# Twelve quads of every pass multiplied with the batch on partitions and summed by ScalarE; turned blocks moved in right behind their way out

### What is the reference?

```python
e = jnp.stack([tbl_0[ids[:, 0]], ..., tbl_31[ids[:, 31]]], axis=1)   # (1024, 32, 64)
rows, cols = np.triu_indices(32, k=1)                                # 496 pairs of fields
p, q = e[:, rows, :], e[:, cols, :]
pij = jnp.einsum('bpe,dpe,bpd->bp', p, kernel, q)                    # kernel (64, 496, 64), float32
z = pij @ W.T + b                                                    # W (256, 496)
h = jnp.concatenate([z, dense_ctx], axis=1)                          # dense_ctx (1024, 16)
h = jnp.maximum(h @ W_top1 + b_top1, 0.0)                            # (272, 512)
h = jnp.maximum(h @ W_top2 + b_top2, 0.0)                            # (512, 256)
y = h @ W_top3                                                       # (1024, 1)
```

### What does the change do?

Steps of the blocks 4 to 15 whose other fields are 0 to 3 (24 of the 124 steps, twelve quads) become "B" steps. They leave their place and are put, four at a time, at six places of the pass. For a B macro the operands change sides: 128 rows of the batch of `xt` are stationary and 256 columns of the kernel's weights move, so that the product has the batch on partitions. VectorE multiplies it by the gathered rows as they are (`xb`, untransposed), into one of two buffers `bprod`. No `sel` matmul follows; ScalarE sums each run of 64 columns with an activation that has an accumulator output, 16 of them for a macro, at most four behind each macro of its program. The sums (`b_sums`) are turned into `acc` by 4 or 8 matmuls against the identity in the last quarter of the pass. VectorE waits for the summing of a B macro two before. The blocks 0 and 1 get buffers of their own (7 + 4 instead of 8), their two tiles are turned one by one, and `mixed` is built at most 4 macros ahead, where it was 6. On the DMA queue of SyncE a block of one tile is moved in one block behind its way out as before, and a block of two tiles right behind it.

```diff
+B_FIRST = 4
+B_PLACES = (2, 5, 8, 11, 15, 21)
+B_FIELDS = 4
...
         for m in range(n - n % 2):
-            steps.append(("R", m, n, (2 * n, (2 * m, 2 * m + 1)), (2 * n + 1, (2 * m, 2 * m + 1))))
+            other = n >= B_FIRST and 2 * m < B_FIELDS
+            (b_steps if other else steps).append(
+                ("B" if other else "R", m, n, (2 * n, (2 * m, 2 * m + 1)), (2 * n + 1, (2 * m, 2 * m + 1))))
...
+    for u in range(len(steps) // 4 + 1):
+        for b, place in enumerate(B_PLACES):
+            if place == u:
+                out += b_steps[4 * b:4 * b + 4]
...
-    at = max(first - (6 if p else 1), PLACE[p * BLOCKS + 4 * w + 3], MIX_USES[n - 2][3] + 1 if n > 1 else 0)
+    at = max(first - (4 if p else 1), PLACE[p * BLOCKS + 4 * w + 3], MIX_USES[n - 2][3] + 1 if n > 1 else 0)
...
+B_RATE = 4
+B_PARTS_AT, parts = {}, []
+for i in range(NM):
+    B_PARTS_AT[i], parts = parts[:B_RATE], parts[B_RATE:]
+    parts += [(i, part) for part in range(16 if is_b(i) else 0)]
...
             for b in range(TURNED, NB):
                 move_out(b)
-                if b > TURNED:
-                    move_in(b - 1)
-                if (b - 1) % BLOCKS == BLOCKS - 1:
-                    load_dense((b - 1) // BLOCKS - 1)
+                behind = int(tiles_in(b) == 1)
+                if b - behind >= TURNED and tiles_in(b - behind) == tiles_in(b):
+                    move_in(b - behind)
+                if b % BLOCKS == 0 and b // BLOCKS >= 2:
+                    load_dense(b // BLOCKS - 2)
...
-                for s in range(k):
+                for j in range(2 if is_b(i) else 0):
+
+                    s, at = (first, P * j) if k == 2 else (first + 2 * j, 0)
+                    for h in range(2):
+                        mm = pe.matmul(t_ps[:, i % TBUFS, h, 256 * j:256 * (j + 1)],
+                                       xt[64 * h:64 * h + 64, STEPS[s][2], XT_AT[p] + at:XT_AT[p] + at + P],
+                                       kres[64 * h:64 * h + 64, s * P:(s + 2) * P], start=True, stop=True)
+                for s in range(0 if is_b(i) else k):
...
+                if g in QUARTER_END and q == QUARTERS - 1:
+                    pe.wait_ge(b_summed, b_macros_until(p))
+                    tiles = rows // P
+                    for t in range(tiles):
+                        for col in range(4):
+                            mm = pe.matmul(acc[32 * col:32 * col + 32, 0:rows], b_sums[:, p % 2, t, 32 * col:32 * col + 32],
+                                           wide[:, P * (1 - t):P * (1 - t) + rows],
+                                           start=(t == 0 and not GROUPS[g]), stop=(t == tiles - 1))
...
+                if is_b(i):
+                    if i == min(b for b in B_MACROS if MACROS[b][0] == p):
+                        for b in range(p * BLOCKS, p * BLOCKS + B_BLOCKS):
+                            dve.wait_ge(block_in[SLOT[b]], landed(b))
+                    dve.wait_ge(t_ready, i + 1)
+                    n = B_NUMBER[i]
+                    if n >= BPRODS:
+                        dve.wait_ge(b_summed, n - BPRODS + 1)
+                    to, t = (x.rearrange("p h (j c) -> p (h j) c", j=k // 2)
+                             for x in (bprod[:, n % BPRODS, :, :], t_ps[:, i % TBUFS, :, :]))
+                    nc.vector.tensor_tensor(to, t, factors(i, 0, k), ALU.mult).then_inc(prod_ready, 1)
+                    return
...
+            def sum_b(i, part):
+
+                p, first, k = MACROS[i]
+                n = B_NUMBER[i]
+                h, j, m, half = part // 8, part // 4 % 2, part // 2 % 2, part % 2
+                s, t = (first + m, j) if k == 2 else (first + 2 * j + m, 0)
+                row = pij_row(s, h, half) % P
...
+                x = bprod[:, n % BPRODS, h, 256 * j + 128 * m + 64 * half:256 * j + 128 * m + 64 * half + 64]
+                last = nc.scalar.activation(x, x, ACT.Copy, accum_out=b_sums[:, p % 2, t, row:row + 1])
+                if part == 15:
+                    last.then_inc(b_summed, 1)
...
             for i in range(NM):
...
+                for b, part in B_PARTS_AT.get(i, ()):
+                    sum_b(b, part)
```

More of the change, by code:

```diff
@@ L25 @@
 HALVES = BATCH // HALF
+B_FIRST = 4
+B_PLACES = (2, 5, 8, 11, 15, 21)
+B_FIELDS = 4
 def steps_of_a_pass():
-    steps = []
+    steps, b_steps = [], []
     def extra(kind, w):
@@ L54, in steps_of_a_pass @@
             steps += [extra("Y", n // 4 - 1), extra("Z", n // 4 - 1)]
-    return steps + [extra("Y", 3), extra("Z", 3)]
-STEPS = steps_of_a_pass()
+    steps += [extra("Y", 3), extra("Z", 3)]
+    assert len(b_steps) == 4 * len(B_PLACES)
+    out, quads = [], []
+    for u in range(len(steps) // 4 + 1):
+        for b, place in enumerate(B_PLACES):
+            if place == u:
+                out += b_steps[4 * b:4 * b + 4]
+                quads += [len(steps) // 2 + 2 * b, len(steps) // 2 + 2 * b + 1]
+        out += steps[4 * u:4 * u + 4]
+        quads += [2 * u, 2 * u + 1][:len(steps[4 * u:4 * u + 4]) // 2]
+    return out, quads
+STEPS, QUADS = steps_of_a_pass()
 NSTEPS = len(STEPS)
-assert NSTEPS == FIELDS * (FIELDS - 1) // 8
+assert NSTEPS == FIELDS * (FIELDS - 1) // 8 and sorted(QUADS) == list(range(NSTEPS // 2))
 MACROS = [(p, s, HALF // PASS_ROWS[p]) for p in range(NPASS) for s in range(0, NSTEPS, HALF // PASS_ROWS[p])]
@@ L70, with is_b, last_macro, b_macros_until @@
 QUARTERS = 4
-Q_STEPS = 32
+Q_QUADS = 16
 GROUP = 4
 LAG = TBUFS
+def is_b(i):
+    return STEPS[MACROS[i][1]][0] == "B"
+B_MACROS = [i for i in range(NM) if is_b(i)]
+B_NUMBER = {i: b for b, i in enumerate(B_MACROS)}
+SUM_MACROS = [i for i in range(NM) if not is_b(i)]
+SUM_NUMBER = {i: n for n, i in enumerate(SUM_MACROS)}
+BPRODS = 2
 def quarter_of(i):
     p, s, _ = MACROS[i]
-    return p, s // Q_STEPS
+    return p, QUADS[s // 2] // Q_QUADS
+def last_macro(p):
+    return max(i for i in range(NM) if MACROS[i][0] == p)
+def b_macros_until(p):
+    return sum(1 for i in B_MACROS if MACROS[i][0] <= p)
 def groups():
     out = []
-    for _, members in itertools.groupby(range(NM), quarter_of):
+    for key, members in itertools.groupby(SUM_MACROS, quarter_of):
         members = list(members)
@@ L88, in groups, with slot_of @@
         cuts = [len(members) * k // n for k in range(n + 1)]
-        out += [members[a:b] for a, b in zip(cuts, cuts[1:])]
+        out += [(key, members[a:b]) for a, b in zip(cuts, cuts[1:])]
+        if key[1] == QUARTERS - 2 and quarter_of(SUM_MACROS[-1])[1] == key[1]:
+            out.append(((key[0], QUARTERS - 1), []))
     return out
-GROUPS = groups()
+GROUP_QUARTERS, GROUPS = zip(*groups())
 GROUP_OF = {i: g for g, members in enumerate(GROUPS) for i in members}
[L95 to L99, removed]
+QUARTER_END = [g for g in range(len(GROUPS)) if GROUP_QUARTERS[g:g + 1] != GROUP_QUARTERS[g + 1:g + 2]]
+SUMS_AT = [members[-1] + LAG if members else last_macro(p) + LAG + 1 for (p, _), members in zip(GROUP_QUARTERS, GROUPS)]
+SUMS_BEHIND = {at: g for g, at in enumerate(SUMS_AT) if at < NM}
+assert all(quarter_of(b) == (MACROS[b][0], QUARTERS - 1) for b in B_MACROS)
+SUMS_LEFT = [g for g, at in enumerate(SUMS_AT) if at >= NM]
+assert len(SUMS_BEHIND) + len(SUMS_LEFT) == len(GROUPS)
+assert all(g in QUARTER_END for g in SUMS_LEFT) and len(SUMS_LEFT) <= 2
 assert max(map(len, GROUPS)) + LAG <= PRODS
 def pij_row(s, h, half):
-    quad = s // 2
+    quad = QUADS[s // 2]
     return P * (quad // 16) + 32 * (2 * (s % 2) + h) + 2 * (quad % 16) + half
 FREE_ROW, FREE_ROWS = 28, DENSE // 4
-assert pij_row(NSTEPS - 1, 0, 1) % 32 == FREE_ROW - 1
+assert max(pij_row(s, 0, 1) for s in range(NSTEPS)) == P * (QUARTERS - 1) + 64 + FREE_ROW - 1
 NB = NPASS * BLOCKS
-GSLOTS = 8
+GSLOTS = 7
+B_BLOCKS = B_FIELDS // 2
+def slot_of(b):
+    p, n = b // BLOCKS, b % BLOCKS
+    if n < B_BLOCKS:
+        return GSLOTS + B_BLOCKS * (p % 2) + n
+    return (p * (BLOCKS - B_BLOCKS) + n - B_BLOCKS) % GSLOTS
+SLOT = [slot_of(b) for b in range(NB)]
+BEFORE_IN_SLOT = [max((a for a in range(b) if SLOT[a] == SLOT[b]), default=None) for b in range(NB)]
 def tiles_in(b):
@@ L121, in landed @@
 def landed(b):
-    return sum(32 * tiles_in(i) for i in range(b % GSLOTS, b + 1, GSLOTS))
+    return sum(32 * tiles_in(i) for i in range(b + 1) if SLOT[i] == SLOT[b])
 def needs(i):
@@ L141 @@
 FOLDED = max(e for e, (kind, _) in enumerate(EVENTS) if kind != "x") + 1
-def last_macro(p):
-    return max(i for i in range(NM) if MACROS[i][0] == p)
 YSLOTS = 4
@@ L211 @@
 for n, (p, w, first, _) in enumerate(MIX_USES):
-    at = max(first - (6 if p else 1), PLACE[p * BLOCKS + 4 * w + 3], MIX_USES[n - 2][3] + 1 if n > 1 else 0)
+    at = max(first - (4 if p else 1), PLACE[p * BLOCKS + 4 * w + 3], MIX_USES[n - 2][3] + 1 if n > 1 else 0)
     assert at <= first
     MIX_AT.setdefault(at, []).append(n)
+B_RATE = 4
[3 more added lines that the diff above has]
+    parts += [(i, part) for part in range(16 if is_b(i) else 0)]
+assert not parts
```

(107 more changed lines are left out.)

### Where does the old version spend its time?

One profiled execution on the slowest core, in us unless ns is written; L12 is line 12 of the kernel. 1 busy time (PEld: TensorE's weight loads), 2 busy tenths in 40 slices (PEclk: granted clock), 3 DMA queues, 4 the chain that ended last, 5 costly groups with the idle time before them and its releaser, 6 DMA issues.

```text
span 433.1 us, 11854 instructions
## 1 busy us (share of the span) xinstructions
PE 414.0 (96%) x5140; PEld 297.0 (69%) x5140; DVE 304.9 (70%) x319; ACT 82.7 (19%) x199; POOL 243.0 (56%) x260
## 2 busy tenths in 40 slices
PE   5579999989999999899999999999999999999997
PEld 3348999656777766677777667777776799965442
DVE  0127777777878898879889998889999888850000
ACT  1232305130030032112000603030005011201222
POOL 5777777777777777777777777777770000000000
PEclk9889999999999999999999999999999999999999
DMA  6897111111112333434334433344342100000000
GB/s 193 302 316 267 28 30 31 26 24 30 28 25 41 77 76 77 81 74 86 75 76 82 88 74 77 78 81 93 79 77 56 35 5 4 3 2 2 0 0 1
DMA packets 64246, 30.35 MB, mean 70 GB/s; under 512 B 50913, under 2 KB 57905, under 8 KB 64194
## 3 DMA queue, kind: packets, MB, share of 16 engines
q1 hardware_dynamic: 55458, 20.14, 18.4%
q0 software_dynamic: 8192, 8.40, 9.9%
q10 hardware_dynamic: 544, 1.05, 0.7%
HBM read 24.32 MB, written 5.25 MB: 68 GB/s over the span
## 4 chain that ended last, share of the span: by engine, by line
PE 90%; DMA 2%; POOL 2%; issue 2%; DVE 2%; ACT 1%; SPq 1%; ACTq 0%; DVEq 0%
PE t_ps L430 51%; PE acc L448 26%; PE t_ps L475 10%; POOL gathered L382 2%; PE tp L401 2%; DMA gathered<-tbl_dram,idx 1%; PE tp L406 1%; DVE prod L535 1%; SPq L335 1%; DMA idx<-ids_dram 1%; ACT xt L570 1%; DMA xt<-squares_dram 1%; PE t_ps L504 0%; DVE b_fold L544 0%; ACT w_eff L570 0%
## 5 line engine op out<-in xcount | busy, mean ns | idle before, releaser
L535 DVE TENSOR_TENSOR prod<-t_ps,xt 128x1024 f32<-128x1024 f32 (+1 forms) x248 | 272.1, 1144 | 73.9 <-PE t_ps L430 69.5
L382 POOL DMA_INDIRECT gathered<-tbl_dram,idx x256 | 242.8, 948 | 81.0 <-issue 76.5
L430 PE MATMUL t_ps<-xt,kres 64*128 64x256 f32 (+1 forms) x2480 | 237.3, 342 | 6.1 <-ACT xt L570 3.8
L430 PEld LDWEIGHTS t_ps<-xt,kres 64*128 64x128 f32 x2480 | 197.7, 188 | 45.4 <-issue 23.8
L448 PE MATMUL acc<-prod,sel 128*32 128x256 f32 (+1 forms) x2480 | 120.7, 339 | 0.0
L448 PEld LDWEIGHTS acc<-prod,sel 128*32 128x32 f32 x2480 | 69.6, 110 | 42.0 <-issue 8.7
L570 ACT ACTIVATE mixed<-xt 64x256 f32<-64x256 f32 (+2 forms) x140 | 55.4, 395 | 33.0 <-DMA xt<-squares_dram 26.0
L570 ACT ACTIVATE pij<-acc 128x256 f32<-128x256 f32 (+1 forms) x20 | 6.8, 341 | 200.9 <-PE acc L448 200.9
L475 PE MATMUL t_ps<-pij,w_eff 128*128 128x512 f32 x64 | 28.0, 595 | 0.0
L535 DVE TENSOR_TENSOR prod<-t_ps,mixed 128x1024 f32<-128x1024 f32 (+1 forms) x20 | 20.1, 1003 | 7.5 <-PE t_ps L430 4.0
L475 PEld LDWEIGHTS t_ps<-pij,w_eff 128*128 128x128 f32 x64 | 12.0, 190 | 14.7 <-issue 14.5
(11 more groups left out here) (13 smaller groups left out, 12.7 us busy)
## 6 DMA issues: line engine op xcount, KB each, us to landing
kres<-kres_dram SPq DMA_DIRECT2D x9, 768.0 KB, 6.2
gathered<-tbl_dram,idx POOLq DMA_INDIRECT x256
squares_dram<-turned SPq DMA_DIRECT2D x128, 32.0 KB
xt<-squares_dram SPq DMA_DIRECT2D x32, 128.0 KB
squares_dram<-turned SPq DMA_DIRECT2D x64, 16.0 KB
xt<-squares_dram SPq DMA_DIRECT2D x16, 64.0 KB
pij<-w_pair_dram ACTq DMA_DIRECT2D x1, 512.0 KB, 4.1
pij<-w_dram ACTq DMA_DIRECT2D x1, 512.0 KB, 5.2
```

The source lines that it names most:

```text
L382: pool.indirect_dma_start(out=gathered[b % GSLOTS][:, t, DIM * half:DIM * (half + 1)], out_offset=None, in_=tables[f], in_offset=bass.Indi ...
L430: mm = pe.matmul(t_ps[:, i % TBUFS, h, s * rows:(s + 1) * rows], kres[64 * h:64 * h + 64, (first + s) * P:(first + s + 1) * P], xt[64 * h: ...
L535: last = nc.vector.tensor_tensor(to[:, :, s:s + at, :], t[:, :, s:s + at, :], factors(i, s, at), ALU.mult)
```

### How fast was the old version?

| | |
|---|---|
| median of 3 runs | 435.21 us (435.0 to 435.69) |
| profiled execution | 434.91 us, span 433.1 us, mean granted TensorE clock 0.992 |
| TensorE matmul busy | 414.0 us (96%) |
| VectorE busy | 304.9 us (70%) |
| GpSimd busy | 243.0 us (56%) |
| ScalarE busy | 82.7 us (19%) |
| chain that ended last, by engine | TensorE 90%; no other over 2% |
| of it by line | products L430 51%; sums L448 26%; layers L475 10% |

### What was expected?

TensorE was taken to set the pace, with VectorE becoming an equal limit. Savings of 11.4 us for three passes, about 2.5 us in the last and about 1 us in the first sum to 15 us: 421 us, range 414 to 448 us.

### Did it help?

Run time went up by 0.85%.

| | before | after |
|---|---|---|
| median | 435.11 us (434.97 to 435.69) | 439.44 us (438.74 to 444.98) |
| ratio | | 1.0085, 95% interval 1.0065 to 1.0105 |
| TensorE matmul busy | 414.0 us | 409.8 us |
| ScalarE busy | 82.7 us | 268.6 us |
| chain that ended last | PE 90%, DMA 2% | PE 75%, DMA 9% |

The change made the kernel 0.85% slower. The profiled execution of the kernel after took 444.98 us, longer than the others (its span is 443.2 us, the others' 436.3 to 437.7 us), so lengths read from its trace are some 5 us too large in all; ratios are from the undisturbed runs.

The account below looks back on a forecast made before the run.

Parts of the forecast that it names:

- changes little, since the transfers are off the path: Block transfers through DRAM: moving blocks in earlier was said to change little; no size given.
- The size of the saving: Whole kernel: 11.4 us for three passes at 3.8 us, last about 2.5 us, first about 1 us, sum 15 us.
- VectorE becoming an equal limit: Per eight macros, two of them B: 10.1 us on TensorE and 10.1 us on VectorE as well.
- the matmuls that turn the sums: TensorE, pass of 256 rows: they give about 1 us back of the 5.6 us from dropped sums.
- ScalarE's price: ScalarE: about 252 ns a sum of 64 columns, accumulator output not included; 32 sums, 8.1 us, in 10.1 us.
- the named way to a slower kernel: ScalarE: sums of 0.32 us or more lag 8 us a 256-row pass, about 446 us; slower overall had chance 0.33.
- the sums just fit beside the rest: ScalarE, first 43 us of a pass: 128 sums (32.3 us), three buildings of mixed (9.5 us), two acc copies just fit.

### Why was the prediction wrong?

The prediction was 421 us, 62% for faster; the measured time is 439.44 us, slower by 0.85%.

**Main cause.** From the third pass on, blocks of the batch are turned by VectorE, written to DRAM and read back before TensorE can use them. Where in VectorE's order a block is turned comes out of an estimate in the build. With the sums of twelve quads gone from TensorE the same estimate put 13 of the 32 turns for the third and fourth pass at six macros ahead of their use (a macro is one filling of a pair of PSUM banks), where none had been under eight. Six macros are about 7.6 us, an estimate from 10.1 us for eight; turn, way out and way in take 6.4 us at best and took 12.3 us at the longest wait. TensorE then waited 10.0 us for these transfers in the profiled execution (1.3 us before), with its granted clock at 0.50 for some 5 us behind the longest wait. Turning blocks at least ten macros ahead, one number changed, took the ratio to the kernel before from 1.0085 to 0.9917, about 7.3 us, and the waits to 1.5 us. Without the late turns the change is a gain of 0.8%. ScalarE relieved of 15 of 16 sums, with the turns left late, kept 8.0 us of these waits.

**The step that failed** is the sentence that moving the blocks "changes little, since the transfers are off the path". They were off the path in the trace of the kernel before because of leads that the change itself shortened. Nor did the queue's order change little: with the old order put back the changed kernel took 494.42 us. The prediction took the turns' places as given. It costed the engines' work, and put no term for the chain of turn, way out and way in.

**The size of the saving** was put too high as well. It was 15 us, with VectorE becoming an equal limit and with some 4 us already taken off for the matmuls that turn the sums. With only the sums of twelve quads left out, and so without those 4 us, the kernel took 421.55 us, 13.7 us less. That this is the time predicted for the changed kernel is luck. The gathers were left out of the sum: at 1.25 us each they need 80 us for a pass of 256 rows. The third and fourth pass came to 84 us, with VectorE at times waiting for a gather, and GpSimd held 48% of the chain that ended last, where it had held 2%.

**ScalarE's price** for one sum was right, and the named way to a slower kernel was the wrong one. It asked for 0.32 us a sum; a sum with its accumulator read starts every 0.24 us, against the 0.252 us estimated from longer copies without one. That the sums just fit beside the rest, and so cost nothing, was not right: with 15 of 16 left out the ratio fell by 0.8%, 3.6 us.

**Not foreseen in the first two passes.** They kept nothing of their saving (4 us in the second, by the kernel with the sums left out), even with early turns. VectorE's folding of the bias, 2.6 us in the second pass, held TensorE for 0.66 us before, and for 2.59 us now, with the clock down behind it; moving it to the last pass brought the kernel with early turns from a ratio of 0.9917 to 0.984, 3.4 us. ScalarE's sums cost about 3.3 us in the first two passes: that is what leaving 15 of 16 out saved when the turns were early. The matmuls that turn the sums take 1.05 us in a pass of 256 rows, as predicted, and 0.40 us in one of 128: 3.95 us. The four terms (7.3, 3.4, 3.3 and 3.95) make 18.0 us, and between the kernel with sums merely left out and the changed one lie 4.0%, or 17.4 us. That is a sum of runs made one at a time; late fold and relieved ScalarE were not tried together, so they may overlap.

Here the way in took 2.1 us from issue to use, and a way out landed 1.36 us past the end of its issues, but 3.0 us past them for the block moved in at 275.79 us. For a DMA on GpSimd's path the Trainium skill ("DMA: Bandwidth & Descriptors", Anatomy of one DMA — SWDGE (gpsimd) path) gives a fixed part of about 2.0 us, most of it until the last byte is confirmed as landed. The 2.1 us of the way in, a transfer of SyncE's queue, are near it.

### What carries over to other kernels?

- When work leaves the busiest engine, look up what sets the place of everything that must arrive ahead of it. A lead counted in steps shrinks in time as steps get faster, and one that comes from an estimate in the build can move when the estimate's inputs do. Compare the orders, not only the work.
- Read how long each feeding chain takes (here 6.4 us at best from turn to use) and how far ahead of its use it starts, and weigh both at the new pace. In the old trace the turns could have come earlier: one block's last gather was issued by 249.3 us and its turn came at 260.0 us.
- Look again at short jobs on an engine that becomes an equal limit: the bias fold of 2.6 us held TensorE for 0.66 us before and for 2.59 us after.

### What did the runs show of the hardware?

An activation with an accumulator output leaves two records that overlap. One started every 0.24 us, no more than the 0.252 us that were estimated for one without the output. The timeline of ScalarE, kernel after, from 269.3 us:

```profile
269.59 0.19 ACT L748 ACTIVATION_READ_ACCUMULATOR bprod<-bprod 128x1 f32 x1
269.69 0.24 ACT L748 ACTIVATE bprod<-bprod 128x64 f32<-128x64 f32 x1
269.83 0.19 ACT L748 ACTIVATION_READ_ACCUMULATOR bprod<-bprod 128x1 f32 x1
269.92 0.24 ACT L748 ACTIVATE bprod<-bprod 128x64 f32<-128x64 f32 x1
```

The durations add to 0.43 us, but the next one starts after 0.24: take the distance of the starts, not the sum. For TensorE, waits of 3.85 and 2.59 us inside a stretch of dense work were each followed by matmuls at the lower clock, 0.50 granted: 24 records of products in 5.49 us, where 2.79 is the rate at full clock, and 32 records of sums in 3.45 us, where 1.93 is usual.
